# Own keys' values product as three fp32r passes, placed two pairs later, with the value gathers and one weight split reordered

## What was changed

The own keys' product becomes three fp32r products, of parts that ScalarE and VectorE make in new `split_own` functions, and stands ahead of the values product of the next unit's second pair (for the last unit, two outputs into the tail). `q_hi` has one buffer, not two, and a unit's queries are split one pair later, ahead of the key split. GpSimd issues the gathers of cached values ahead of the own values' load, each with a wait of its own. The block-diagonal mask is 4 columns, broadcast. The last load of an adapter table waits for the last unit, and VectorE's last weight split for the second block stands ahead of the rope tables.

```diff
-        q_hi = sb(att, "q_hi", [P, 2, HKH, P], F32R)
+        q_hi = sb(att, "q_hi", [P, HKH, P], F32R)
+        own_hi = sb(att, "own_hi", [P, HKH, P], F32R)
...
-        diag = sb(att, "diag", [P, HKH, P])
+        diag = sb(att, "diag", [P, HKH])
...
# SyncE
-            sp.wait_ge(scored, ALL_PAIRS)
+            sp.wait_ge(unit_done, UNITS)
             for m, row in enumerate(adapters(PRE_GROUPS * SEQ_PER_GROUP, SEQ_PER_GROUP, 15)):
                 load_b_gu(slice(PRE_GROUPS, GROUPS), m, row)
...
# TensorE, values
-                if g == HKH - 1:
-                    pe.wait_ge(own_made, u + 1)
-                    pe.wait_ge(vown_in[u % 2], 16 * (u // 2 + 1))
-                    nc.tensor.matmul(o_ps[:, u % 2], vown[:, u % 2], own_diag[:].rearrange("p g c -> p (g c)"),
-                                     start=False, stop=True).then_inc(unit_done, 1)
+
+            def own_values(u):
+                pe.wait_ge(own_lo_made, u + 1)
+                pe.wait_ge(vown_lo_made, u + 1)
+                hi, lo = (o[:].rearrange("p g c -> p (g c)") for o in (own_hi, own_lo))
+                nc.tensor.matmul(o_ps[:, u % 2], vown_lo[:, u % 2], hi, start=False, stop=False)
+                nc.tensor.matmul(o_ps[:, u % 2], vown_hi[:, u % 2], hi, start=False, stop=False)
+                nc.tensor.matmul(o_ps[:, u % 2], vown_hi[:, u % 2], lo, start=False, stop=True).then_inc(unit_done, 1)
...
                     output((n - OUT_LAG) // PAIRS, (n - OUT_LAG) % PAIRS)
+                if n % HKH == 1 and n > HKH:
+                    own_values(n // HKH - 1)
                 values(n)
...
             for j in range(ALL_PAIRS - OUT_LAG, ALL_PAIRS):
+                if j == ALL_PAIRS - OUT_LAG + 2:
+                    own_values(UNITS - 1)
                 output(j // PAIRS, j % PAIRS)
...
# ScalarE
             def split_q(u):
                 act.wait_ge(q_in[u % 2], 16 * (u // 2 + 1))
-                nc.scalar.copy(q_hi[:, u % 2], q[:, u % 2]).then_inc(q_hi_made, 1)
+                if u >= 1:
+                    act.wait_ge(scored, HKH * u)
+                nc.scalar.copy(q_hi[:], q[:, u % 2]).then_inc(q_hi_made, 1)
...
+            def split_own(u):
+                act.wait_ge(own_made, u + 1)
+                nc.scalar.copy(own_hi[:], own_diag[:]).then_inc(own_hi_made, 1)
+                act.wait_ge(vown_in[u % 2], 16 * (u // 2 + 1))
+                nc.scalar.copy(vown_hi[:, u % 2], vown[:, u % 2]).then_inc(own_hi_made, 1)
...
+                if n % HKH == 1 and n < ALL_PAIRS - HKH:
+                    split_q(n // HKH + 1)
                 if n + 3 < ALL_PAIRS:
                     split_k(n + 3)
-                if n % HKH == 0 and HKH <= n < ALL_PAIRS - HKH:
-                    split_q(n // HKH + 1)
+                if n % HKH == 0 and n > 0:
+                    split_own(n // HKH - 1)
...
# VectorE (its loop gets split_q and split_own at the same places as ScalarE's)
+            def split_own(u):
+                dve.wait_ge(own_hi_made, 2 * u + 1)
+                nc.vector.tensor_tensor(own_lo[:], own_diag[:], own_hi[:].bitcast(F32), ALU.subtract).then_inc(own_lo_made, 1)
+                dve.wait_ge(own_hi_made, 2 * u + 2)
+                nc.vector.tensor_tensor(vown_lo[:, u % 2], vown[:, u % 2], vown_hi[:, u % 2].bitcast(F32), ALU.subtract
+                                        ).then_inc(vown_lo_made, 1)
...
-                nc.vector.tensor_tensor(own_diag[:], own_ps[:, 0:P].unsqueeze(1).to_broadcast([P, HKH, P]), diag[:],
+                nc.vector.tensor_tensor(own_diag[:], own_ps[:, 0:P].unsqueeze(1).to_broadcast([P, HKH, P]),
+                                        diag[:].unsqueeze(2).to_broadcast([P, HKH, P]),
                                         ALU.mult).then_inc(own_made, 1)
...
                 if i == 6:
                     rope_tables()
-                if blk + 1 < len(BLOCK_ORDER) and 3 <= tile < 3 + KT:
-                    split_w(blk + 1, tile - 3)
...
# GpSimd, load_unit
                 if u >= 2:
-                    pool.wait_ge(unit_done, u - 1)
-                pool.dma_start(vown[:, u % 2], v_d[half, b].rearrange("t g d -> g t d")).then_inc(vown_in[u % 2], 16)
+                    pool.wait_ge(pv_done, HKH * (u - 1))
                 for i in range(CHUNKS):
                     nc.gpsimd.indirect_dma_start(
...
+                if u >= 2:
+                    pool.wait_ge(unit_done, u - 1)
+                pool.dma_start(vown[:, u % 2], v_d[half, b].rearrange("t g d -> g t d")).then_inc(vown_in[u % 2], 16)
```

More of the change, by code:

```diff
@@ L69 @@
 C_DIAG = C_FIRST + E3
-C_COLS = C_DIAG + HKH * P
+C_COLS = C_DIAG + HKH
 def constants():
@@ L83, in constants @@
     c[:, C_FIRST:C_FIRST + E3] = E3 - np.arange(E3)
-    c[:, C_DIAG:C_DIAG + HKH * P] = row[:, None] // S == np.arange(HKH * P)[None, :] // P
+    c[:, C_DIAG:C_DIAG + HKH] = row[:, None] // S == np.arange(HKH)[None, :]
     return c
@@ L195, in build @@
         vrow = sb(att, "vrow", [P, UNITS, CHUNKS], I32)
+        vown_hi = sb(att, "vown_hi", [P, 2, D], F32R)
         vc = (vc0, vc1)
@@ L207, in build @@
         kl = (kl0, kl1, kl2)
+        vown_lo = sb(split, "vown_lo", [P, 2, D], F32R)
+        sb(split, "pad9", [P, 2 * KEYS + 2 * L + HKH * S])
+        own_lo = sb(split, "own_lo", [P, HKH, P], F32R)
         split.close()
@@ L416, in build @@
         own_made = sem("own_made")
+        own_hi_made = sem("own_hi_made")
+        own_lo_made = sem("own_lo_made")
+        vown_lo_made = sem("vown_lo_made")
         pv_done = sem("pv_done")
@@ L551, in _ @@
             sp.dma_start(keyno[:], t["const"][:, C_KEY:C_KEY + L]).then_inc(keyno_in, 16)
-            sp.dma_start(diag[:], t["const"][:, C_DIAG:C_DIAG + HKH * P].rearrange("p (g c) -> p g c", g=HKH)
-                         ).then_inc(diag_in, 16)
+            sp.dma_start(diag[:], t["const"][:, C_DIAG:C_DIAG + HKH]).then_inc(diag_in, 16)
             sp.dma_start(ids[:], t["ids"]).then_inc(ids_in, 16)
@@ L749, in scores @@
                 klo = kl[u % K_BUFS][:, :, PSIZE * g:PSIZE * g + PSIZE]
-                qhi, qlo = q_hi[:, u % 2, g, :], q_lo[:, u % 2, g, :]
+                qhi, qlo = q_hi[:, g, :], q_lo[:, u % 2, g, :]
                 for o, pages in ((sc[:, SC0:512], slice(0, NPP // 2)), (sc[:, 512:SC0 + KEYS], slice(NPP // 2, NPP + 1))):
@@ L1156, in _ @@
                     split_k(1)
-                    split_q(1)
                     exps(0)
@@ L1181, in _ @@
                     exps(n + 2)
+            split_own(UNITS - 1)
             read_o(UNITS - 1)
@@ L1357, in norm_probs @@
                                         ALU.mult).then_inc(normed, 1)
+            def split_own(u):
[4 more added lines that the diff above has]
+                                        ).then_inc(vown_lo_made, 1)
             def split_q(u):
                 dve.wait_ge(q_hi_made, u + 1)
-                nc.vector.tensor_tensor(q_lo[:, u % 2], q[:, u % 2], q_hi[:, u % 2].bitcast(F32), ALU.subtract
+                nc.vector.tensor_tensor(q_lo[:, u % 2], q[:, u % 2], q_hi[:].bitcast(F32), ALU.subtract
                                         ).then_inc(q_lo_made, 1)
@@ L1473, in _ @@
                     assert n_setup[0] == 22
+                if blk + 1 < len(BLOCK_ORDER) and 3 <= tile < 3 + KT:
+                    split_w(blk + 1, tile - 3)
                 if i == 6:
                     rope_tables()
-                if blk + 1 < len(BLOCK_ORDER) and 3 <= tile < 3 + KT:
-                    split_w(blk + 1, tile - 3)
                 if i == PASSES - 5:
```

## The program it belongs to

```python
q = rope(rmsnorm(x @ Wq.T)); k = rope(rmsnorm(x @ Wk.T)); v = x @ Wv.T
kc = k_cache[block_table].reshape(bsz, 512, 8, 128)      # cached keys, values alike
k_all = concatenate([kc, k], axis=1)                     # 512 cached + 32 own keys
v_all = concatenate([vc, v], axis=1)
scores = einsum('bqhd,bkhd->bhqk', q, k_all) * SCALE     # heads repeated 4 times
probs = softmax(where(valid, scores, -1e30))
o = einsum('bhqk,bkhd->bqhd', probs, v_all).reshape(bsz, 32, 4096)
x = x + o @ Wo.T
# then x = x + L1(x), x + L2(x), x + L3(x): gated MLP and two linear layers with adapters
```

## Baseline

| what | value |
|---|---|
| median of 3 runs | 1453.35 us (1452.24 to 1453.85) |
| profiled execution, its time and span | 1454.52 us, 1452.6 us |
| TensorE busy | 1434.5 us, 99% |
| VectorE busy | 1029.8 us, 71% |
| ScalarE busy | 915.7 us, 63% |
| TensorE busy from 0 to 420 us | 407.58 us |
| TensorE busy from 700 to 960 us | 258.95 us of 260 |
| VectorE busy from 700 to 960 us | 222.46 us of 260 |
| own values product (L789) | 64 of them, first at 329.6 us, last at 1094.8 us |
| chain that ended last | TensorE 74%, issue 12%, GpSimd 7%, DMA 3%, VectorE 2% |

### Profiler output for the unedited kernel

How to read it: one execution, slowest core, us unless ns; L and a number is a source line. 1 busy time by engine, 2 the same in 40 slices (tenths; PEclk the granted TensorE clock), 3 DMA queues, 4 the chain that set the end, 5 groups by cost and what they waited for, 6 DMA issues and landing times.

```text
span 1452.6 us, 29355 instructions
## 1 busy us (share of the span) xinstructions
PE 1434.5 (99%) x8574; PEld 1237.6 (85%) x8574; DVE 1029.8 (71%) x2275; ACT 915.7 (63%) x2132; POOL 566.9 (39%) x567
## 2 busy tenths in 40 slices
PE   8999999999999999999999999999999999999998
PEld 6788888877899999999998998999998888888886
DVE  6788898859988888888899888888883221114743
ACT  5677777758977777777788777777773111113420
POOL 1677777744444444444444444444430000000000
PEclk9999999999999999999999999999999999999999
DMA  7334344578777777777899989777757534230001
GB/s 258 106 109 144 111 120 146 155 253 283 199 205 209 208 208 206 208 208 207 214 302 257 228 225 228 213 208 207 208 154 164 164 96 116 68 103 1 1 0 58
DMA packets 269722, 245.37 MB, mean 169 GB/s; under 512 B 38082, under 2 KB 237010, under 8 KB 266130
## 3 DMA queue, kind: packets, MB, share of 16 engines
q1 hardware_dynamic: 236946, 145.81, 36.1%
q0 software_dynamic: 30912, 88.45, 21.5%
q10 hardware_dynamic: 1728, 9.44, 1.7%
HBM read 210.59 MB, written 27.26 MB: 164 GB/s over the span
## 4 chain that ended last, share of the span: by engine, by line
PE 74%; issue 12%; POOL 7%; DMA 3%; DVE 2%; ACT 1%; ACTq 0%; POOLq 0%; DVEq 0%
PE o_ps L783 14%; PE pt_ps L763 7%; POOL rs L1743 5%; PE sc L752 4%; PE sc L754 4%; PE out_ps L800 4%; PE sc L753 4%; PE out_ps L802 4%; PE out_ps L801 4%; PE o_ps L789 4%; PE bank L871 3%; PE bank L875 3%; PE bank L867 3%; PE bank L881 3%; DMA q<-q_d 2%
## 5 line engine op out<-in xcount | busy, mean ns | idle before, releaser
L1757 POOL DMA_INDIRECT vc<-in_vcache,vrow x256 | 271.6, 1061 | 78.2 <-issue 78.2
L783 PEld LDWEIGHTS o_ps<-pT,vc 128*128 128x128 f32 x2048 | 266.5, 191 | 27.1 <-ACT pT L1097 6.8
L783 PE MATMUL o_ps<-pT,vc 128*128 128x128 f32 x2048 | 271.6, 275 | 3.2 <-ACT pT L1097 2.1
L1346 DVE CUSTOM_DVE_ANT_0 probs<-sc,mask 128x544 f32<-128x544 f32 x256 | 184.7, 721 | 93.0 <-PE sc L754 93.0
L1069 ACT ACTIVATE probs<-probs,rows 128x544 f32<-128x544 f32 x256 | 192.4, 751 | 46.2 <-DVE rows L1346 46.2
L1097 ACT COPY pT<-pt_ps 128x512 f32<-128x512 f32 x256 | 150.0, 586 | 103.1 <-PE pt_ps L763 102.2
L1368 DVE TENSOR_TENSOR kl<-kc,k_hi 128x544 fp32r<-128x544 f32 x256 | 184.5, 721 | 3.3 <-ACT k_hi L1082 3.3
L1755 POOL DMA_DIRECT2D vown<-v_d x64 | 47.6, 744 | 332.8 <-PE o_ps L789 332.8
L752 PE MATMUL sc<-k_hi,q_lo 128*128 128x256 f32 (+1 forms) x512 | 168.5, 329 | 4.1 <-DVE rows L1346 1.7
L1082 ACT CAST k_hi<-kc 128x544 fp32r<-128x544 f32 x256 | 162.8, 636 | 0.0
L718 PE MATMUL mm<-w_hi,xt_lo 128*128 128x512 f32 x384 | 159.1, 414 | 1.9 <-ACT w_hi L1027 1.9
(11 more groups left out here) (182 smaller groups left out, 2929.1 us busy)
## 6 DMA issues: line engine op xcount, KB each, us to landing
kc<-in_kcache SPq DMA_DIRECT2D x1024, 64.0 KB
q_d<-stage SPq DMA_DIRECT2D x64, 256.0 KB, 2.4
q<-q_d POOLq DMA_DIRECT2D x64, 256.0 KB, 4.8
w_raw<-in_wqkv SPq DMA_DIRECT2D x11, 1024.0 KB, 5.8
wo_raw<-in_wo ACTq DMA_DIRECT2D x8, 1024.0 KB, 8.7
w_f<-in_w_gu SPq DMA_DIRECT2D x11, 512.0 KB, 4.1
b_gu<-in_b_gu SPq DMA_DIRECT2D x32, 172.0 KB, 5.9
a_gu_raw<-b_gu SPq DMA_DIRECT2D x10, 512.0 KB, 5.5
```

The costliest lines, as they stand in the source:

```text
L783: last = nc.tensor.matmul(o_ps[:, u % 2, g * P:(g + 1) * P], vc[u % 2][:, c, D * g:D * g + D], pT[:, n % 2, c * P:(c + 1) * P], start=(g = ...
L1346: nc.vector.tensor_tensor_reduce(out=probs[:, n % 2, 0:KEYS], in0=sc[:, SC0:SC0 + KEYS], in1=mask[:], scale=-SCALE, scalar=BIG, op0=ALU.ad ...
L1757: nc.gpsimd.indirect_dma_start(out=vc[u % 2][:, i, :], out_offset=None, in_=t["vcache"], in_offset=bass.IndirectOffsetOnAxis(ap=vrow[:, u, ...
```

## Forecast, written ahead of the run

TensorE was taken to bound the attention stretch, busy all the time from 420 to 700 us. About 9 us gained, less 5, plus 1, made 5 us faster: 1448 us, range 1440 to 1461.

## On the chip

New time over old: 0.9955, so close to no change.

| comparison | kernel before | changed kernel | ratio, 95% interval |
|---|---|---|---|
| first, 6 runs each | 1452.92 us | 1446.64 us | 0.9955 [0.9943, 0.9968] |
| again on the chip of the last experiment, 15 and 5 runs | 1452.59 us | 1445.26 us | 0.9952 [0.9939, 0.9966] |

The change takes 6.3 us off (7.3 in the second comparison), 0.45 to 0.48%. The forecast was 1448 us. The profiled execution's own time is 1445.59 us, its span 1443.7 us; TensorE is busy 98%, VectorE 76%, ScalarE 67%.

What follows compares the result with a forecast made beforehand.

Steps and rivals of the forecast that it cites:

- gave this move 1 us: Opening, second block's weights: VectorE's last split moved ahead of the rope tables may give back 1 us.
- 0.16 us per unit: Own keys' product on TensorE: three fp32r passes of about 0.70 us replace 0.86 us, 10 us over 64 units.
- 5 to 7 us given back: Units splitting output weights and opening pairs: the query split does not fit; some 9 units pay up to 0.8 us each.
- VectorE's extra 0.9 us per unit: Own product's subtractions: 0.69 us like q's plus a small one of 0.2; VectorE goes from about 10 to about 11 us.
- 0.35 us of waiting in every unit: Strongest opposing case: TensorE waits for the keys' low part, 22 us less 10 gained, 1465 us; chance of slower 0.24.
- the slack ahead of the scores: Between key split and scores: 0.38 us; the added query split should just fit, its step growing 0.70 us.
- The earlier gathers of cached values: Gathers of cached values issued earlier: they hit no wait that the forecast sees; no gain or loss given.
- forecast of 5 us: Whole kernel: 55 units times 0.16, about 9, less 5, plus 1, so 5 us faster; chance of faster 0.54.
- 4 us net: Own product over the whole kernel: about 9 us gained in 55 units, less 5 where its extra work does not fit.

Runs made afterwards that it cites:

- the last experiment: The changed kernel, and it with VectorE's last weight split behind the rope tables again, timed on one chip: 1445.26 us and 1449.35 us.

## Looking back

### Why the prediction came out right, and where its sum was wrong

The main cause of the gain is the smallest line of the change: VectorE's last weight split for the second projection block, moved ahead of the rope tables. With that move alone undone the changed kernel took 1449.35 us, with it 1445.26 us on the same chip: 4.1 of the 7.3 us gained there. With that move alone done, the kernel before took 0.997 of its time, 4.4 us less.

The forecast gave this move 1 us. That is the term that was mis-sized. The rope tables (the tables of angles that rotate queries and keys) hold VectorE for 4.6 us, and TensorE waited 2.0 us for the split behind them. What the forecast missed is the clock: TensorE's granted clock is 1.00 in the matmuls ahead of the wait, and behind it eight passes run at half the pace, 0.43 us apart instead of 0.23, which are the levels of 1.2 and 2.4 GHz. From 36 to 44 us the mean granted clock is 0.79, and 1.00 where the wait is gone. In these traces the wait costs 2.04 us, the slow passes 1.6.

The Trainium skill, page "TensorE: Matmul & The Clock Gate", section "What's actually happening", has a clock of two levels that falls when the engine idles; both levels are in these rows.

The forecast saved 0.16 us per unit by turning the own keys' fp32 product of 0.86 us into three fp32r passes of 0.70. That step was right: the steady unit (the time from one unit's own product to the next, away from the stretches with extra work) went from 12.10 to 11.92 us, 0.18 us less. The Trainium skill, page "FP8 and Floating Point Precision", section "TensorE Precision Notes", counts four passes through the array for a true fp32 product. The 0.86 us measured here is 3.7 passes of 0.23 us, near to that.

The forecast had 5 to 7 us given back in the eleven units in which output weights are split as well. That happened: 7.5 us by the pace of the units, while TensorE's waits for the low part of the keys grew from 1.3 to 12.8 us. But its reason was too narrow. It charged VectorE's extra 0.9 us per unit. Without VectorE's subtractions those waits were still 11.9 us, and with the own product back in fp32, without any split of its operands, still 9.0 us. Of the 7.5 us, 2.8 come with the new order alone (the queries split later, the own product still in fp32 but placed later) and 2.2 with VectorE's subtractions. The other 2.5 come with the passes and ScalarE's copies, and 2.0 of them are only gain of the passes that does not arrive in these units. The timeline of the changed kernel in that stretch, ScalarE and TensorE, shows the copies on the way:

```profile
363.11 0.63 ACT L1098 CAST k_hi<-kc 128x544 fp32r<-128x544 f32 x1
...
363.65 0.61 ACT L1111 CAST own_hi<-own_diag 128x512 fp32r<-128x512 f32 x1
...
364.17 0.29 ACT L1113 CAST vown_hi<-vown 128x128 fp32r<-128x128 f32 x1
364.37 0.61 ACT L1140 CAST wo_hi<-wo_raw 128x512 fp32r<-128x512 f32 x1
...
364.86 0.36 PE L759 MATMUL sc<-k_hi,q_lo 128*128 128x256 f32 x1 [0.23 <-DVE kl L1399]
364.89 0.75 ACT L1083 ACTIVATE probs<-probs,rows 128x544 f32<-128x544 f32 x1
```

ScalarE runs these without a gap, and the exponential stands behind them; VectorE's reciprocal of the row sums needs it, the next key split stands behind that, and TensorE waits for the key split. In this stretch both engines are nearly full: VectorE (third busy time) 60.8 and ScalarE 57.4 of 62 us, while TensorE is busy 54.6. VectorE is the fuller one and waits only once there, 0.2 us, so what TensorE waits for is VectorE's own line of work.

```profile
338.00:400.00 62.00, 54.61 (x394) 48.95 (x393) 60.80 (x142) 57.43 (x132) 25.43 (x29) 1.00 0.71 204
```

With VectorE's subtractions left out and the copies kept, VectorE had to wait for ScalarE's exponentials instead. Between 320 and 370 us these waits came to 2.6 us in 6 times, where the changed kernel has 0.8 us in 3:

```profile
DVE rows L1377 <- ACT probs L1082: 2.6, 6, 1.0
```

So with the copies there, time taken off VectorE was in part lost in waiting for ScalarE. Which part of the new order costs the 2.8 us, the later queries (in one buffer and ahead of the keys) or the new place of the product, was not separated.

The new order also gained time, in a place that the forecast did not price. Before, the queries of the second unit were split ahead of the first pairs' exponentials: ScalarE waited 2.20 us for their load, VectorE for ScalarE, and TensorE 1.72 us for VectorE.

```profile
310.93 0.62 ACT L1074 CAST q_hi<-q 128x512 fp32r<-128x512 f32 x1 [2.20 <-DMA q<-q_d]
311.58 0.69 DVE L1361 TENSOR_TENSOR q_lo<-q,q_hi 128x512 fp32r<-128x512 f32 x1 [2.09 <-ACT q_hi L1074]
312.97 0.39 PE L752 MATMUL sc<-k_hi,q_lo 128*128 128x256 f32 x1 [1.72 <-DVE rows L1346]
```

With that split behind the first pair's work the wait is gone. From the first scores to the first values product it took 13.14 us in the kernel before and 13.25 with the weight split moved alone, but 11.14 to 11.16 in all six traces with the new order. These 2.0 us were not tried alone.

The forecast feared 0.35 us of waiting in every unit. That did not come: in the steady stretch TensorE is busy 280.0 of 280 us, and the slack ahead of the scores stayed at 0.39 us in the step that took the query split, because the own product made that step 0.70 us longer. The earlier gathers of cached values were said to hit no wait. TensorE's wait for gathered values is 0.8 us, once, before and none in the first trace of the changed kernel, but 1.1 us, once, in the second; this part was not tried alone, nor were the broadcast mask and the later load of the adapter table.

So the forecast of 5 us came close partly by luck. The moved split was to give 1 us and gave 4.1. The own product was to give 4 us net, and everything but the moved split gave 3.2, of which some 2.0 arise ahead of the first values product, where the forecast had no gain. From that product to the end, the four traces with the three passes and all their splits are only 1.4 to 3.4 us shorter than the two with the fp32 product at its old place. One loss at the end belongs to this: TensorE's waits for the low part of the attention output grew from 0.2 to 1.1 us.

### What to carry to other kernels

Price a wait of TensorE by the matmuls behind it, too: look at the granted clock of the stretch, since a wait of 2 us cost nearly twice its length in the traces here. Where two helper engines feed each other, test the spare time in the stretch with the most side work, and not in the steady one: time taken off one engine can be lost in waiting for the other. Of a gain of 0.18 us in each of 64 units, two thirds can be paid back in eleven of them. When an order is changed, look at the first round as well: a wait that occurs once, of 1.7 us here, is easily left out of a sum per unit.

### What the runs showed of the hardware that was not expected

In all three traces with the wait of 2.04 us, of an engine that had run at the full clock, the clock fell to half behind it. The fall came only after TensorE had taken up work again: 1.05 us after in the trace shown (resumed at 37.57 us, first slow pass at 38.62, granted clock 0.50 from 38.6 to 42.0), 1.58 us in the other two, each time for about eight passes.

Such a fall does not follow from a wait's length alone. In four of the eight traces the clock also fell to half for 3 to 4 us between 11 and 16 us, among waits of at most 1.2 us; the other four have waits of like length there and no fall. And in 5 of the 32 executions of the kernel before, on the two chips of the experiments, the mean granted clock of the launch is 1.00, where one fall of 3.4 us would leave 0.999. So the 1.6 us of slow passes are what these traces show, and not a fixed price of the wait.

The lead at the front is not always kept. With the move done alone in the kernel before, the first transposes came 3.75 us earlier in the profiled execution (44.65 against 48.40 us), but the first scores only 1.0 us earlier (306.52 against 307.49). TensorE waited five times, 1.6 us in all, for VectorE's rotated queries, 0.78 us of it ahead of those first transposes; the rest of the lost lead is not explained. It need not be the move's doing: of the two traces with the split put back one also took 1.9 us longer between the same two points (260.97 against 259.10 us). The runs with the move done alone spread from 1450.02 to 1453.09 us.
